# A small block of routing matmuls moved behind a logit block, and two row stores moved from ScalarE's queue to SyncE's

**Profiler page.** One profiled execution on the slowest core, in us unless ns is written; L12 is line 12 of the kernel. 1 busy time (PEld: TensorE's weight loads), 2 busy tenths in 40 slices (PEclk: granted clock), 3 DMA queues, 4 the chain that ended last, 5 costly groups with the idle time before them and its releaser, 6 DMA issues.

```text
span 2531.8 us, 30996 instructions
## 1 busy us (share of the span) xinstructions
PE 2365.1 (93%) x11841; PEld 1908.6 (75%) x11841; DVE 1405.5 (56%) x2399; ACT 848.2 (34%) x1052; POOL 268.4 (11%) x243
## 2 busy tenths in 40 slices
PE   6899999999999999999899999986959999998998
PEld 4788887777777777777777777875747779876666
DVE  7786353233333333445689886635864323548876
ACT  3132231121121211121267776623843123233442
POOL 3000320000000000010111111002121100202000
PEclk9999999999999999999999999997979999998999
DMA  4255733532132321233788999767874322344884
GB/s 144 55 137 133 150 91 98 133 100 75 52 91 59 92 74 52 62 120 116 273 289 308 356 347 293 255 183 218 314 252 120 107 75 69 107 148 141 315 279 143
DMA packets 168012, 406.67 MB, mean 161 GB/s; under 512 B 69491, under 2 KB 69781, under 8 KB 167837
## 3 DMA queue, kind: packets, MB, share of 16 engines
q1 hardware_dynamic: 145054, 343.04, 42.2%
q0 software_dynamic: 17008, 47.45, 6.4%
q10 hardware_dynamic: 5774, 13.81, 2.0%
HBM read 360.49 MB, written 56.76 MB: 165 GB/s over the span
## 4 chain that ended last, share of the span: by engine, by line
PE 81%; DVE 10%; DMA 4%; issue 3%; ACT 2%; DVEq 0%; SPq 0%; ACTq 0%; POOL 0%; POOLq 0%
PE PS L308 17%; PE PS L309 16%; PE PS L310 16%; PE PS L1145 7%; PE PS L921 4%; PE PS L563 2%; DVE low L300 2%; PE PS L1435 2%; PE PS L1806 2%; PE PS L3035 2%; PE PS L1813 2%; PE PS L1815 2%; PE PS L1814 2%; PE PS L2251 1%; PE PS L327 1%
## 5 line engine op out<-in xcount | busy, mean ns | idle before, releaser
L300 DVE TENSOR_TENSOR low<-raw,high 128x1024 fp32r<-128x1024 f32 x467 | 566.4, 1252 | 127.2 <-ACT high L288 124.2
L288 ACT ACTIVATE high<-raw 128x1024 fp32r<-128x1024 f32 x476 | 484.0, 1056 | 312.5 <-PE PS L310 238.3
L308 PE MATMUL PS<-high,xt_high 128*125 128x512 f32 x1280 | 518.6, 405 | 29.2 <-DVE xt_low L336 10.9
L309 PE MATMUL PS<-low,xt_high 128*125 128x512 f32 x1280 | 511.7, 400 | 0.0
L310 PE MATMUL PS<-high,xt_low 128*125 128x512 f32 x1280 | 510.1, 399 | 0.0
L308 PEld LDWEIGHTS PS<-high,xt_high 128*125 128x125 f32 x1280 | 241.7, 189 | 92.9 <-DVE xt_low L336 12.1
L310 PEld LDWEIGHTS PS<-high,xt_low 128*125 128x125 f32 x1280 | 241.0, 188 | 62.6
L309 PEld LDWEIGHTS PS<-low,xt_high 128*125 128x125 f32 x1280 | 241.8, 189 | 57.9
L1169 ACT ACTIVATE y_high<-PS 125x512 fp32r<-125x512 f32 x80 | 47.8, 598 | 507.9 <-PE PS L310 507.9
L1180 DVE TENSOR_TENSOR y_low<-PS,y_high 125x512 fp32r<-125x512 f32 x80 | 55.3, 692 | 291.6 <-ACT y_high L1169 291.6
L1145 PE MATMUL PS<-y_high,a_kind 125*125 125x512 f32 x400 | 158.4, 396 | 0.0
(11 more groups left out here) (516 smaller groups left out, 3889.0 us busy)
## 6 DMA issues: line engine op xcount, KB each, us to landing
raw<-in_L_ffn_ew SPq DMA_DIRECT2D x96, 512.0 KB
raw<-in_L_gnn_weight SPq DMA_DIRECT2D x64, 512.0 KB
raw<-in_L_ffn_k_w SPq DMA_DIRECT2D x64, 512.0 KB, 7.7
raw<-in_L_ffn_q_w SPq DMA_DIRECT2D x64, 512.0 KB
raw<-in_L_ffn_v_w SPq DMA_DIRECT2D x64, 512.0 KB
raw<-in_L_ffn_f_w SPq DMA_DIRECT2D x64, 512.0 KB, 6.2
adjacency<-a_stage SPq DMA_DIRECT2D x10, 1120.0 KB
a_kind<-adjacency POOLq DMA_DIRECT2D x8, 1367.2 KB, 8.5
```

The costliest lines, as they stand in the source:

```text
L288: a.e.activation(high_of(i)[:, 0:w], RAW[PLACE_OF[i]][:, 0:w], ACT.Copy).then_inc(*a.step(part_high, 1, [("high", i)]))
L300: v.e.tensor_tensor(LOW[p][:, 0:w], RAW[p][:, 0:w], high_of(i)[:, 0:w], ALU.subtract).then_inc(*v.step(signal, 1, [("low", i)]))
L308: p.e.matmul(dst, xh[:, kt, xs], wh[:, c], start=first and j == 0, stop=False)
L309: p.e.matmul(dst, xh[:, kt, xs], wl[:, c], start=False, stop=False)
```

**Starting point.**

| | us |
|---|---|
| median of 3 runs | 2539.95 |
| lowest, highest | 2533.6, 2540.01 |
| the profiled execution | 2533.6 |
| its span in the trace | 2531.8 |
| TensorE busy (matmul) | 2365.1 (93%) |
| VectorE busy | 1405.5 (56%) |
| ScalarE busy | 848.2 (34%) |
| GpSimd busy | 268.4 (11%) |

**Computes.**

```python
node = jnp.zeros(x.shape[:2], dtype=jnp.int32)
for _ in range(DEPTH):
    logit = jnp.einsum('bsd,bsd->bs', x, nw[node]) + nb[node]
    node = 2 * node + 1 + (logit > 0).astype(jnp.int32)
leaf = node - NN
h = act(jnp.einsum('bsd,bsdl->bsl', x, w1[leaf]) + b1[leaf])
return jnp.einsum('bsl,bsld->bsd', h, w2[leaf]) + b2[leaf]
```

**Patch.** The routing matmuls of k (`route_tokens_tensor`) were issued by TensorE inside the qv logits of tile 3, behind the first of their four weight parts; they now come behind all four. The helper's `beside` argument is gone. The stores of x1 for tiles 0 and 1, each two transfers, were issued by ScalarE, which waited for x1 between its weight parts; SyncE now issues them ahead of the stores of xn1, on the semaphores that these use as well.

```diff
-    def node_logits(p, f, t, dst, xh, xl, xs, *key, beside=None):
+    def node_logits(p, f, t, dst, xh, xl, xs, *key):
...
-            if j == 0 and beside:
-                beside()
...
-        def decide_qv(t, beside=None):
+        def decide_qv(t):
             p.wait_ge(at("xl", "xn1", t), at("right qv", t - 2) if t > 1 else at("z out", 1, 1))
-            node_logits(p, "qv", t, bank(t % 2)[0:PT, :], XTH, XTL, cols(t), "logits qv", t, beside=beside)
+            node_logits(p, "qv", t, bank(t % 2)[0:PT, :], XTH, XTL, cols(t), "logits qv", t)
...
         route_ranks_tensor(p, "k", 1, 4, at("xl", "xn1", 3))
-        decide_qv(3, beside=lambda: route_tokens_tensor(p, "k", 1, 4))
+        decide_qv(3)
+        route_tokens_tensor(p, "k", 1, 4)
         decide_qv(4)
...
         for t in range(TT):
             high_parts(a, gate_to(a, 1, t, 1))
-            if t < 2:
-                a.wait_ge(at("x1", t), at("x1", TT + t), a.before(esem[t]))
-                move_rows(a, x1d[t * PT:(t + 1) * PT, :], U[:, t, :], esem[t], "x1 stored", t)
...
+        for t in range(2):
+            store_x1(t)
         for t in range(2):
             store_xn1(t)
```

**After the run.** The kernel now needs 0.61% more time.

| | before | after |
|---|---|---|
| median, us | 2539.98 | 2555.14 |
| lowest, highest, us | 2533.6, 2541.75 | 2554.89, 2557.93 |
| the profiled execution's span, us | 2531.8 | 2551.2 |
| ratio (95% interval) | | 1.0061 (1.0044 to 1.0079) |

The changed kernel is 0.6% slower, by 15.2 us. Both kernels do the same work (TensorE busy 2365.1 us before, 2369.5 after). The difference begins in the stretch between the second gated tile and the first logits. First VectorE's timeline after the change, 1185 to 1230 us (start us, duration us): the first and the last instruction of the second gated tile (the first one is at 1190.79 in the earlier trace rows), and then the two normalizations.

The account below looks back on a forecast made before the run. The prediction took the chain of waits through right_kqv, the gather's 7.48 us and TensorE's turn at 1263.30 as the bound. Its terms, -0.76 - 0.18 = -0.94 us, gave 2539.0 us, range 2532 to 2543 us.

Parts of the forecast that it names:

- The step that failed: SyncE's queue: issues nothing from 1179.97 to 1203.35 us, so stores start when they did; VectorE first needs them at 1201.14.
- The strongest way to a slower time: SyncE's weight queue: store landing past 1201.14 delays VectorE; 8 us late gives about 2548 us; slower by over 0.3%: 0.04.
- Routing matmuls behind the logit block: TensorE, fourth qv logit block: ends 0.47 + 0.29 = 0.76 us sooner, and the gather comes about 0.76 us sooner.
- ScalarE freed from its waits: ScalarE, idle 8.94 us for u_rows before the first store: both parts made earlier, next gate sum gains at most 0.18 us.

**Why the prediction was wrong.**

The kernel was forecast all but unchanged at 2539.0 us (0.94 us faster), with 2532 to 2543 us as the range; it became 15.2 us slower.

**The step that failed: that the stores of x1 would start on SyncE when they did on ScalarE, because SyncE issues nothing between 1179.97 and 1203.35 us.** An empty stretch in an issuing engine's timeline was read as a free engine. It was a blocked one: the trace of the kernel before has SyncE's weight load waiting for TensorE's gate matmuls for 23.3 us, and the stores were put behind that load in the same list. The main cause of the loss is this place in the list. In the trace after the change the first store was issued at 1209.38 though its rows were complete at 1188.79, VectorE stood 13.55 us before the normalization that overwrites the stored rows, and with the stores placed ahead of the four waiting loads, on the same engine and queue, the kernel took 2537.94 us against 2537.49 us for the kernel before (ratio 1.0000). With the stores moved as in the change, and nothing else, it took 2555.57 us. The Trainium skill, "Trainium Architecture — The Big Picture", section "Inside one NeuronCore", states that each engine has its own instruction stream and that the engines synchronize only through semaphores. The trace agrees: two stores whose data had been ready for 20.6 and 16.2 us were issued only behind a semaphore wait of another instruction of their own stream.

**The risk was named at the wrong place.** The strongest way to a slower time was said to be a store that lands late among the weights on a shared queue, at about 2548 us if 8 us late, with "the idle queue speaks against it". The direction was right, and so was the price of one microsecond for each that VectorE waits: 13.9 us of waiting put the first logits off by 13.9 us. Most of the lateness came from the issue, though, which the forecast took to be on time. Sharing with the weights added less: with 2 MB of weights issued just ahead, the DMA engines worked for 5.7 us behind the last store's issue; with the stores ahead of the loads, on the same queue, they were done in 2.5 us. So some 3 of the 13.9 us are an estimate for the sharing. The Trainium skill, "DMA: Bandwidth & Descriptors", section "Issuing engines are not separate DMA queues", says that starting transfers from several engines only saves the sequencer's time to issue them, usually little. In this case one store instruction took 0.38 to 0.97 us to issue after the change, but its place in the issuing engine's list was worth 15 us, because of what that engine waits for first.

**Routing matmuls behind the logit block, forecast at -0.76 us.** Five small matmuls were taken out of a block of logit matmuls that the gather of the rows waits for. The direction was right and the size was not: relative to the comparison of the tile before, the gather came 0.40 us sooner. The forecast had added up the 0.29 us of the five and 0.47 us in front of them. But the 0.47 us were idle time of the weight loads (PEld) and not of the matmuls, and matmuls overlap: the one in front of the five started at 1248.87 and lasted until 1249.26, and the five began at 1249.29. The logit matmuls on either side of the five started 0.56 us apart, against 0.23 us for their neighbours, so the five and the wait for them held the block up by 0.33 us there. In the whole time the gain can't be seen (with the routing matmuls alone moved: ratio 1.0000, 0.9988 to 1.0011).

**ScalarE freed from its waits, forecast at -0.18 us.** Without the stores ScalarE makes its weight part earlier, and VectorE's next gate sum was to gain 0.18 us by that. It gained nothing. The 0.18 us in front of the gate sum ended with TensorE's result, and was no delay by the weight part. The sum followed that of the tile before by 1190.79 - 1185.22 = 5.57 us before, and by 1192.21 - 1186.64 = 5.57 us after, though VectorE by then sat idle for 2.29 us.

**What the forecast lacked: a late input also costs clock.** While VectorE waited and caught up, TensorE stood 8.00 and 5.17 us, its granted clock fell from 1.00 to 0.50 (1.2 GHz), and the next 96 matmuls, the first logits, took 19.66 us instead of 17.10. With constant transposes filling the wait the clock stayed at 1.00 and they took 17.12 us. The Trainium skill, "TensorE: Matmul & The Clock Gate", section "What's actually happening", has the clock follow how busy TensorE has been; the two runs agree. The filling did not lower the end time measurably (2555.01 us against 2555.14); the stores landed 0.9 us later in its trace.

**What stays open.** 13.9 us of later start and 2.6 us of slower matmuls make 16.5 us, while the medians differ by 15.2 us. Where the other 1.3 us went back was not settled; the rest of the span, behind the second gated tile, is 1339.6 us in the trace of before and 1347.8 us in that of the kernel with the stores ahead of the loads, though their medians differ by 0.5 us, so single traces can't settle it.

**What to carry to other kernels.**

Before an instruction is moved to another engine, list what stands ahead of it there and what each of those instructions waits for. In the timeline, an issuing engine that shows nothing may be free or blocked; the view of waits for that engine tells which, and one line of it (23.3 us) would have shown that these stores come late. A store that something waits for can stay on a prefetching engine, as it did here at 2537.94 us, if it is placed ahead of the prefetches that wait for buffers to come free.

**What the runs showed of the hardware that I had not expected.**

The granted clock had fallen to 0.59 on the mean of the ten microseconds in which TensorE did 1.93 us of work, and it was still 0.50 in the first six of the logits, although they kept TensorE busy for 5.50 us of them; in the six behind it was 0.98. So a stop of 8 us and one of 5 us were also paid for behind their end, by 2.6 us.
